# A graph kernel's dense hops: ring place and section columns in one loaded word, landing counts from a tile number per eight groups

**Profile.** The page is one execution under the profiler, slowest core; times in us unless marked ns, Lnnn a source line. Parts: engine busy times, 40 slices in busy tenths (PEclk is TensorE's granted clock), DMA queues, the critical chain, the costliest instruction groups (busy, mean ns, idle before and its releaser), DMA issues. The chain is left out here.

```text
span 9322.9 us, 211621 instructions
## 1 busy us (share of the span) xinstructions
PE 7333.7 (79%) x47184; PEld 5505.1 (59%) x47184; DVE 6765.5 (73%) x31661; ACT 6056.4 (65%) x15292; POOL 6233.7 (67%) x6574
## 2 busy tenths in 40 slices
PE   5777777776999999999967777777776777777775
PEld 4555555555666666666656556556555566656664
DVE  7888888886777777777766666666666666666667
ACT  4888888886556555555556666666665666666664
POOL 5777777776666666666547777777736777777772
PEclk7777777777999999999989999999998999999998
DMA  3222222222666666666656666666645566666663
GB/s 85 54 54 54 54 53 54 53 53 80 207 205 208 206 207 207 204 207 208 195 149 173 171 174 171 172 173 172 173 130 169 172 171 172 172 172 172 172 171 108
DMA packets 1174625, 1388.71 MB, mean 149 GB/s; under 512 B 212603, under 2 KB 880028, under 8 KB 1174028
## 3 DMA queue, kind: packets, MB, share of 16 engines
q1 hardware_dynamic: 963382, 949.73, 32.2%
q0 software_dynamic: 210448, 433.19, 19.4%
q10 hardware_dynamic: 480, 2.48, 0.1%
HBM read 874.50 MB, written 182.91 MB: 113 GB/s over the span
## 5 line engine op out<-in xcount | busy, mean ns | idle before, releaser
L749 POOL DMA_INDIRECT tails<-node_rows,tables x4836 | 4562.1, 943 | 2331.1 <-issue 1390.6
L2186 ACT ACTIVATE att<-att,low 128x128 f32<-128x128 f32 x4992 | 1594.7, 390 | 1365.1 <-DVE low L2057 1261.4
L2026 DVE SCALAR_TENSOR_TENSOR acc<-acc,fade,banks 128x129 f32 x4992 | 1739.6, 348 | 940.4 <-issue 434.0
L711 POOL DMA_INDIRECT l_rows<-in_x_dram,l_idx x1664 | 1597.4, 960 | 507.2 <-issue 479.7
L2137 PE MATMUL banks<-rt,weight_t 128*128 128x129 f32 x9984 | 1562.8, 290 | 457.5 <-DVE acc L2026 428.7
L2040 DVE TENSOR_TENSOR rt<-banks,tails 128x128 f32<-128x128 f32 x4992 | 1103.4, 284 | 917.8 <-DMA tails<-node_rows,tables 722.2
L2137 PEld LDWEIGHTS banks<-rt,weight_t 128*128 128x128 f32 x9984 | 1290.4, 195 | 667.4 <-issue 431.9
L2122 PE MATMUL banks<-tables,k_sb 128*128 128x512 f32 x2496 | 1376.1, 635 | 10.8 <-ACT right L2164 10.1
L2107 PE MATMUL banks<-right,window 128*128 128x128 f32 x9984 | 1356.7, 279 | 26.7
L2128 PE MATMUL banks<-ident,rt 128*128 128x128 f32 x4992 | 796.6, 282 | 698.5 <-DVE rt L2040 501.2
L2107 PEld LDWEIGHTS banks<-right,window 128*128 128x128 f32 x9984 | 1234.4, 194 | 69.5 <-DVE tile_low L2048 65.1
(11 more groups left out here) (353 smaller groups left out, 9825.8 us busy)
## 6 DMA issues: line engine op xcount, KB each, us to landing
window<-qt SPq DMA_DIRECT2D x4992, 64.0 KB
agg<-pairs_kept SPq DMA_DIRECT2D x832, 384.0 KB
pairs_kept<-agg SPq DMA_DIRECT2D x416, 384.0 KB
rows_in<-tile_rows SPq DMA_DIRECT2D x208, 512.0 KB
tails<-node_rows,tables POOLq DMA_INDIRECT x4836
l_rows<-in_x_dram,l_idx POOLq DMA_INDIRECT x1664
node_rows<-agg SPq DMA_DIRECT2D x4, 1024.0 KB, 6.0
out_dram<-result SPq DMA_DIRECT2D x3, 1024.0 KB
```

Of the source, the lines that this page charges most:

```text
L711: e.indirect_dma_start(out=rows[:, g, t, :], out_offset=None, in_=of, in_offset=bass.IndirectOffsetOnAxis(ap=idx[:, b, first + t:first + t ...
L749: e.indirect_dma_start(out=rows[:, g % TAILS, t, :], out_offset=None, in_=of, in_offset=bass.IndirectOffsetOnAxis(ap=dense_others[:, at:at ...
L2026: e.scalar_tensor_tensor(to, to, fade[:, g8, t:t + 1], bank[b_acc + t // 2][:, t % 2 * WIDE:t % 2 * WIDE + WIDE], ALU.mult, ALU.add).then_ ...
L2186: last = s.e.activation(weight[:, g2, t, :], att[:, g2, t, :], ACT.Exp, scale=-1.0, bias=low[:, g8, t + 1:t + 2])
```

**Old kernel.**

| what | us |
|---|---|
| median of 3 runs | 9330.32 (9323.24 to 9330.53) |
| the profiled execution, its own time | 9324.86 |
| its span | 9322.9 |
| TensorE matmul busy | 7333.7 (79%) |
| VectorE busy | 6765.5 (73%) |
| GpSimd busy | 6233.7 (67%) |
| ScalarE busy | 6056.4 (65%) |

**Reference program.**

```python
for _ in range(N_HOPS):                      # 3
    h = agg[head]
    t = agg[tail]
    left = h @ q_w
    right = jnp.tanh(rel * t @ k_w)
    att = jnp.sum(left * right, axis=1)
    seg_max = jax.ops.segment_max(att, head, num_segments=n)
    e = jnp.exp(att - seg_max[head])
    seg_sum = jax.ops.segment_sum(e, head, num_segments=n)
    w = e / seg_sum[head]
    msg = w[:, None] * rel * t
    summed = jax.ops.segment_sum(msg, head, num_segments=n)
    cnt = jax.ops.segment_sum(jnp.ones_like(att), head, num_segments=n)
    agg = summed / jnp.maximum(cnt, 1.0)[:, None]
    norm = jnp.linalg.norm(agg, axis=1, keepdims=True)
    agg = agg / jnp.maximum(norm, 1e-12)
    out = out + agg + entity_emb
```

**Patch.** One word now holds a tile's place in the ring (from bit 13 up) and its section's first column (below). As the product and the update of one pipeline step belong to different groups, 5 apart in the first hop and 7 in the others, there are two rows of words, one for each distance; the table is built once, ahead of the hops. VectorE loads eight words on each even group for product and update together, in place of twelve for the product and eight for the update, and takes the parts out with a mask and a shift. The landing counts, which were loaded before, are computed in registers: once in eight groups a tile's number is loaded, and each group derives its two counts from it.

```diff
-        words_at = PAIR * z.slot_groups // 2
+        words_at = z.slot_tiles + GROUP * 8
         visit_rows = tables[:, 0:words_at].bitcast(I32)
-        column_row, wide_row, pair_row = visit_rows[0:1, 0:z.slot_tiles], visit_rows[32:33, 0:z.slot_tiles], visit_rows[64:65, :]
+        column_row, tile_row_of = visit_rows[0:1, 0:z.slot_tiles], visit_rows[32:33, 0:z.slot_tiles]
+        word_rows = ((5, visit_rows[64:65, :]), (7, visit_rows[96:97, :]))
...
-        def load_pair_words(s, e_type, lag, held):
-            if s.i % 2 == 0 and s.live(lag):
+        def load_words(s, word_row, lag, held):
+            if s.i % 2 == 0 and s.i >= lag:
                 _, held[:] = nc.values_load_multi_w_load_instructions(
-                    pair_row[:, bass.ds(s.at(lambda i: PAIR // 2 * (i - lag)), PAIR)], engines=[e_type],
-                    min_val=0, max_val=1 << 15, skip_runtime_bounds_check_because="places in a ring and counts of transfers")
-            if s.live(lag):
-                first, rest = s.i % 2 * GROUP, 8 + s.i % 2 * 2
-                in_ring = [nc.s_assert_within(place, 0, (TAILS * GROUP - 1) * z.D, skip_runtime_bounds_check_because="a tile's place in the ring")
-                           for place in held[first:first + GROUP]]
-                return in_ring, held[rest:rest + 2]
+                    word_row[:, bass.ds(s.at(lambda i: GROUP * (i - lag)), 2 * GROUP)], engines=[mybir.EngineType.DVE],
+                    min_val=0, max_val=TAILS * GROUP << PLACE_AT, skip_runtime_bounds_check_because="a place in a ring beside a count of sections")
+            return held[s.i % 2 * GROUP:s.i % 2 * GROUP + GROUP]
...
-                        e.activation(wide_row[:, stretch(a)], bank[k + 4][0:1, 0:n], ACT.Copy, scale=float(WIDE))
+                        e.activation(tile_row_of[:, stretch(a)], bank[k + 4][H // 2:H // 2 + 1, 0:n], ACT.Copy)
+                        for r in (H, H + H // 2):
+                            last = e.activation(low_of[r:r + 1, stretch(a)], bank[k + 4][0:1, 0:n], ACT.Copy, scale=float(WIDE))
+                    last.then_inc(s_left.h, 1)
...
+                        e.tensor_copy(visit_words[:, :, H // 2], visit_tile)
+                        e.wait_ge(s_cut.h, 11)
+                        e.tensor_scalar(visit_words[:, :, H], tile_parts[:, 0, :], float(1 << PLACE_AT), None, ALU.mult)
+                        e.tensor_scalar(visit_words[:, :, H + H // 2], tile_parts[:, 0, :], float(1 << PLACE_AT), None, ALU.mult).then_inc(s_cut.h, 1)
...
+                    for r, (later, to) in zip((H, H + H // 2), word_rows):
+                        s = GROUP * later
+                        wide = low_of[r:r + 1, :]
+                        e.memset(to[:, z.slot_tiles + s:words_at], 0)
+                        e.tensor_copy(to[:, 0:s], bank[4][r:r + 1, 0:s])
+                        for k, a in enumerate(stretches):
+                            n = stretch(a).stop - a
+                            b = max(a, s)
+                            e.tensor_tensor(to[:, b:a + n], bank[k + 4][r:r + 1, b - a:n], wide[:, b - s:a + n - s], ALU.add)
+                        e.tensor_copy(to[:, z.slot_tiles:z.slot_tiles + s], wide[:, z.slot_tiles - s:z.slot_tiles])
...
+                later, word_row = word_rows[0 if first else 1]
...
-                    q = load_two_groups(s, mybir.EngineType.DVE, wide_row, (z.sections - 1) * WIDE, lag, wides_held)
                     if s.live(lag):
                         e, g2, g8 = s.e, s.slot(lag, 2), s.slot(lag, RING)
+                        words = words_held[s.i % 2 * GROUP:s.i % 2 * GROUP + GROUP]
                         s.wait_ge((s_sums, done(lag)))
                         for t in range(GROUP):
                             if t:
                                 s.wait_ge((s_added_in[t - 1], done(lag)))
-                            to = acc[:, bass.ds(q[t], WIDE)]
+                            at = nc.s_assert_within(words[t] & ((1 << PLACE_AT) - 1), 0, (z.sections - 1) * WIDE,
+                                                    skip_runtime_bounds_check_because="a section's columns")
+                            to = acc[:, bass.ds(at, WIDE)]
                             e.scalar_tensor_tensor(to, to, fade[:, g8, t:t + 1], bank[b_acc + t // 2][:, t % 2 * WIDE:t % 2 * WIDE + WIDE],
                                                    ALU.mult, ALU.add).then_inc(s_added_in[t].h, 1)
 
+                def landed_until(s, lag):
+
+                    e, k, (even, odd, capped) = s.e, (s.i - lag) % TURN, landed_in_block
+                    if k == 0:
+                        _, (tile,) = nc.values_load_multi_w_load_instructions(
+                            tile_row_of[:, bass.ds(s.at(lambda i: GROUP * (i - lag)), 1)], engines=[mybir.EngineType.DVE],
+                            min_val=0, max_val=z.dense_tiles - 1, skip_runtime_bounds_check_because="a tile's number")
+                        for r, more in ((even, GROUP - 1), (odd, 2 * GROUP - 1)):
+                            e.reg_alu(r, tile, more, ALU.add)
+                            e.reg_alu(r, r, 3, ALU.arith_shift_right)
+                            e.reg_alu(r, r, 16 * GROUP, ALU.mult)
+                            e.reg_add(r, r, tails_base)
+                        e.reg_add(even, even, 16 * GROUP)
+                    counts = (even, odd) if k % 2 == 0 else (odd, even)
+                    for n, (to, of, past) in enumerate(zip(until_landed, counts, (k % 2 * 16 * GROUP, 0))):
+                        e.reg_alu(capped, of, 16 * GROUP * (k // 2) + past, ALU.add)
+                        e.reg_alu(capped, capped, tails_base + 16 * GROUP * ceil((z.dense_groups - n) / 2), ALU.min)
+                        e.reg_alu(to, capped, tails_base, ALU.max)
+
                 def product(s, lag):
-                    words = load_pair_words(s, mybir.EngineType.DVE, lag, words_held)
+                    words = load_words(s, word_row, lag, words_held)
                     if s.live(lag):
-                        e, g8, places, landed = s.e, s.slot(lag, RING), *words
-                        for r, count in zip(until_landed, landed):
-                            e.reg_alu(r, count, 1, ALU.max)
+                        e, g8 = s.e, s.slot(lag, RING)
+                        landed_until(s, lag)
                         of = bank[b_rel + s.slot(lag, 2)][:, :].rearrange("p (t d) -> p t d", d=z.D)
                         s.wait_ge((s_rel if first else s_copied, done(lag)))
                         for s_in, r in zip(s_landed, until_landed):
                             e.wait_ge(s_in.h, r)
                         for t in range(GROUP):
-                            last = e.tensor_tensor(rt[:, g8, t, 0:z.D], of[:, t, :], tails_flat[:, bass.ds(places[t], z.D)], ALU.mult)
+                            at = nc.s_assert_within((words[t] >> PLACE_AT) * z.D, 0, (TAILS * GROUP - 1) * z.D,
+                                                    skip_runtime_bounds_check_because="a tile's place in the ring")
+                            last = e.tensor_tensor(rt[:, g8, t, 0:z.D], of[:, t, :], tails_flat[:, bass.ds(at, z.D)], ALU.mult)
                         last.then_inc(s_made.h, 1)
```

More of the change, by code:

```diff
@@ L35 @@
 FAR = 2048
-PAIR = 12
+PLACE_AT = 13
 IN_BLOCK = P // GROUP
@@ L691, in gnn_two_layers @@
         spare_at = dense_at + z.dense_tiles
-        assert PAIR * z.slot_groups // 2 >= z.slot_tiles and spare_at + 2 * BANK + GROUP * P <= 4 * z.slot_tiles
+        assert spare_at + 2 * BANK + GROUP * P <= 4 * z.slot_tiles
+        assert (z.sections - 1) * WIDE < 1 << PLACE_AT and TAILS * GROUP << PLACE_AT < 1 << 24
         tails_base = 16 * z.slot_tiles // RING
@@ L1801, in tiles_hot @@
                         e.tensor_copy(tile_int[:, 0, :], visit_tile).then_inc(s_cut.h, 1)
-                        e.tensor_scalar(tile_int[:, 1, :], visit_tile, float(GROUP), None, ALU.add).then_inc(s_cut.h, 1)
-                        e.wait_ge(s_cut.h, 10)
+                        e.wait_ge(s_cut.h, 9)
                         e.scalar_tensor_tensor(tile_hot, spread[:, 0:spread_over].unsqueeze(1).to_broadcast([P, z.sblocks, spread_over]), 1.0,
@@ L1857, in _ @@
                     e.tensor_scalar(slot_high, tile_words[:, :, :], 16, None, ALU.arith_shift_right).then_inc(s_cut.h, 1)
-                    e.wait_ge(s_cut.h, 16)
+                    e.wait_ge(s_cut.h, 14)
                     e.scalar_tensor_tensor(tail, slot_low, -float(FIRST), valid, ALU.add, ALU.mult).then_inc(s_cut.h, 1)
-                    e.wait_ge(s_cut.h, 17)
+                    e.wait_ge(s_cut.h, 15)
                     e.tensor_scalar(slot_low, slot_high, 7, None, ALU.arith_shift_right).then_inc(s_cut.h, 1)
                     e.tensor_scalar(slot_high, slot_high, P - 1, None, ALU.bitwise_and).then_inc(s_cut.h, 1)
-                    e.wait_ge(s_cut.h, 19)
+                    e.wait_ge(s_cut.h, 17)
```

(13 more changed lines are left out.)

**Estimate beforehand.** VectorE was taken to bound the second and third hop: net 0.4 us a pair over 208 pairs and two hops saves 170 us, the first hop 40 us, less 8 us of preparation, giving 9130 us, range 9030 to 9280.

**Outcome.** New time over old: 1.0317, so slower.

The changed kernel takes 9624.13 us (median of 4 runs, 9614.55 to 9628.29) against 9327.56 us for the kernel before: a ratio of 1.0317, 95% interval 1.0299 to 1.0335. It is 297 us slower.

A forecast was written before the change was run, and what follows sets the result against it.

The forecast's parts named there:

- VectorE sets the pace of the last two hops, and its large gaps are its own: Second and third hop: VectorE sets the pace, 10.9 us a pair of groups, and every larger gap is its own.
- What the change saves, 0.97 us a pair of groups: Second and third hop: dropping the eight-word load saves 0.63 us a pair, loading eight words instead of twelve 0.34 us.
- What it adds, 0.55 us a pair: Added a pair: masks 0.08 to 0.32 us, counts 0.1 to 0.4, tile number with arithmetic 0.1 to 0.2; middle 0.55.
- The first hop, 40 us: First hop: TensorE is busy 1941 of 2120 us, so less of the saving comes through, 40 us.
- Preparation, 8 us: Ahead of the hops: preparing two rows of words adds an estimated 8 us, once.
- gathers that stay below the hop's time: GpSimd's gathers, 943 ns and about 0.30 us of issue each: about 2000 us a hop, still below the shortened hop.
- The way to slower that the prediction named: Second and third hop: masks, shifts and counts don't fuse, 1.5 us a pair against 0.97, giving 9540 us; slower 0.11.

**Why the prediction missed.**

**The step that failed.** The prediction took the change's price to be the instructions that it adds and removes, each by its duration, and gave 9130 us. It had no term for the code's own length and place. The measured outcome, 297 us slower, comes from that. The change made VectorE's loop 35 instructions longer a turn (a turn is eight groups) and moved it. The code comes in packets of 8.2 KB; counted in stretches of 128 instructions, the loops of the second and third hop came to touch four stretches instead of three, and their code was fetched again in each turn: 5.3 packets a turn instead of 0.3, and 3.03 us instead of 0.27 from the loop's branch to the next instruction on VectorE's queue. With 50 one-column fills put ahead of these loops and nothing else altered, the changed kernel took 9263 us instead of 9624; with 128 such fills, which leave the loops where they were in their stretches, 9619 us. And the kernel before, moved by 93 fills so that one of its loops touches four stretches, went from 9325 to 9580 us. The fetches cost 361 us; the change without them gains 62 us (ratio 0.9936, interval 0.9920 to 0.9953), where about 200 had been forecast. The missing part is the work that the change adds, told below.

**VectorE sets the pace of the last two hops, and its large gaps are its own.** That held for the time lost. The profile named landings as releasers of the gaps ahead of the products, but stops in VectorE's own queue went into the turn whole: with the fetches the second hop's turn of eight groups is 45.98 us, without them 42.29, and nothing of the 3.69 us between was made up later in the turn. In the kernel before it was 42.68.

**What the change saves, 0.97 us a pair of groups.** That held, and was a little low. The load of columns ahead of the even update is gone, and with it the 0.55 us gap; the load ahead of the even product shrank from 1156 to 645 ns, 0.51 us instead of the 0.34 that the prediction read from the old load of eight words (820 ns, taken while products were running).

**What it adds, 0.55 us a pair.** That was mis-sized. Without the fetches a pair gains only 0.05 to 0.10 us (a quarter of 42.68 less 42.49 or 42.29), so about 1.0 us is added, not 0.55; this is the difference to the saving, 0.63 + 0.51 us, not a measurement of its own. The masks are the largest part: each is an instruction of its own between the wait for the update before and the next update, so updates start 0.55 us apart instead of 0.48, some 0.4 to 0.5 us a pair, estimated at 0.08 to 0.32. The tile's number and its arithmetic, once in eight groups, take about 1.1 us from the load to the last of them, 0.28 us a pair, estimated at 0.1 to 0.2: a load of one word costs 542 ns, nearly as much as one of eight (645 ns). Counts and shifts fused better (one or two instructions of mostly 45 to 105 ns a group), but an odd product that had no gap now has one of about 0.3 us, and starts 0.17 us later behind the update ahead of it.

**The first hop, 40 us, because TensorE is busy most of the time there and less of the saving comes through.** The size was met, 0.70 us in each of 51 turns or 36 us, but by luck: no sum led to the 40 us, and the reason failed. Without the fetches the second and third hop gained 0.39 and 0.19 us a turn, so more came through in the first hop than in them, not less. Why stays open. The first hop's loop of 334 instructions, the longest of the three, touches three stretches and keeps its code.

**Preparation, 8 us, and gathers that stay below the hop's time.** The preparation's price does not stand out: in three traces with the change the first product starts at 2318.8 to 2324.3 us, in two without it at 2319.9 and 2320.7. The gathers took 946 ns each, before 943, and nothing shows that they limit a hop.

**The way to slower that the prediction named** (unfused register work, 9540 us) came near the measured time by its number, but not by its cause: with all of the register work in place and the loops moved by 50 fills the kernel took 9263 us.

**What to carry to other kernels.**

Before the time of a change inside a long loop is put down to the change, look at the queue of code packets by stage and at the time between a loop's branch and the next instruction: here five packets and some 3 us in every turn meant that the loop no longer stayed loaded, and moving it by 50 instructions gave 361 us where the change itself gives 62. A shorter loop should do the same, which was not tried. A load into registers cost nearly the same for one word as for eight (542 and 645 ns), so pack words; but unpack them off the chain of updates, not behind the wait that each link of it starts with, where a mask cost 0.07 us a link. Such an unpacking was not tried either.

**What the runs showed of the hardware that wasn't expected.**

- VectorE's code came in packets of 8.2 KB, five in a turn whose loop touches four stretches of 128 instructions, 0.3 where it touches three. The 16 loops of each of five traces (13 of them the same sorting loops in all five) agree without exception. The Trainium skill ("Runtime: NRT & Kernel Launch", "Instruction fetch mechanics") gives blocks of 16 KiB or 256 instructions and a window of two. By these figures an instruction has 64 bytes, and a packet of 8.2 KB holds 128, an estimate. The blocks of 256 don't fit here: the loops of 310 instructions start 651 instructions apart, so no placing of borders 256 apart lets both touch three blocks, and both were fetched; the measurement decides.
- The fetch after a branch stopped the queue for 2.8 to 3.3 us more than a branch whose target was there (3.03 and 3.54 us against 0.27), and the next border stopped it again, for about 0.4 us in the changed kernel and 0.8 us in the moved kernel before.
- The kernel before had code fetched again in its sorting phase already, in 7 of 13 loops: there the first register instruction behind the branch came 2.8 to 3.3 us after it, in the other six 0.30 to 0.35 us. What this cost the kernel was not measured.
- A load of one word from SBUF into a register of VectorE took 542 ns, one of eight words 594 to 645 ns, one of twelve 1156 ns.
